# One group of x transposes in each quarter of a channel step, instead of two, one, one and none

**Profile.** How to read it: one execution, slowest core, us unless ns; L and a number is a source line. 1 busy time by engine, 2 the same in 40 slices (tenths; PEclk the granted TensorE clock), 3 DMA queues, 4 the chain that set the end, 5 groups by cost and what they waited for, 6 DMA issues and landing times.

```text
span 1828.5 us, 44315 instructions
## 1 busy us (share of the span) xinstructions
PE 1719.5 (94%) x12164; PEld 1691.2 (92%) x12164; DVE 1291.0 (71%) x3538; ACT 977.4 (53%) x2965; POOL 747.2 (41%) x1538
## 2 busy tenths in 40 slices
PE   2999999999999999999999999999999999999998
PEld 1999999999999999999999999999999999999998
DVE  6677776777766777767777767777667767677774
ACT  2555555555555555555555555555555555555553
POOL 5434433444344344344344434433434443443430
PEclk9999999999999999999999999999999999999999
DMA  2354554545455545545545454554554555455553
GB/s 79 118 173 158 180 169 168 179 157 179 158 178 172 165 171 169 175 161 177 171 166 178 160 178 174 164 179 163 173 176 163 176 166 173 161 177 170 167 178 127
DMA packets 72103, 302.83 MB, mean 166 GB/s; under 512 B 5513, under 2 KB 39322, under 8 KB 39450
## 3 DMA queue, kind: packets, MB, share of 16 engines
q1 hardware_dynamic: 72090, 302.67, 50.0%
HBM read 167.90 MB, written 134.75 MB: 166 GB/s over the span
## 4 chain that ended last, share of the span: by engine, by line
DMA 47%; PE 39%; DVE 7%; issue 4%; ACT 2%; SPq 2%; DVEq 0%; POOL 0%; ACTq 0%; POOLq 0%
DMA x<-in_x 31%; PE ps_y L793 29%; DMA out<-x 16%; PE ps_split L819 7%; PE ps_state L864 3%; DVE x L755 2%; DVE toeplitz_proj_k L685 1%; SPq L316 1%; ACT toeplitz_proj_k L487 1%; DVE red L570 1%; ACT state L521 1%; PE ps_split L811 0%; DVE lam_s L679 0%; DVE lam_f L677 0%; SPq L342 0%
## 5 line engine op out<-in xcount | busy, mean ns | idle before, releaser
L793 PE MATMUL ps_y<-readout_decay,state 128*128 128x384 f32 (+1 forms) x2688 | 659.2, 353 | 3.0 <-DVE state L748 2.9
L292 POOL TENSOR_TENSOR readout_decay<-fold,lam_s 128x128 fp32r<-128x128 f32 x254 | 98.2, 409 | 947.4 <-PE ps_y L793 947.4
L521 ACT ACTIVATE state<-ps_state 128x128 fp32r<-128x128 f32 x896 | 247.7, 276 | 384.7 <-PE ps_state L864 375.3
L755 DVE COPY_PREDICATED x<-mask,ps_y 128x256 f32<-128x256 uint8 x1024 | 450.2, 440 | 0.4 <-issue 0.4
L793 PEld LDWEIGHTS ps_y<-readout_decay,state 128*128 128x128 f32 x2688 | 423.4, 191 | 4.0 <-DVE state L748 4.0
L748 DVE TENSOR_TENSOR state<-ps_state,state 128x128 fp32r<-128x128 f32 x896 | 260.3, 291 | 223.9 <-ACT state L521 222.7
L515 ACT ACTIVATE state_t<-ps_y 128x128 f32<-128x128 f32 x896 | 248.4, 277 | 240.0 <-PE ps_y L793 240.0
L819 PE MATMUL ps_split<-ident,x 128*128 128x128 f32 x2048 | 293.9, 276 | 71.6 <-DMA x<-in_x 67.2
L819 PEld LDWEIGHTS ps_split<-ident,x 128*128 128x128 f32 x2048 | 241.8, 142 | 95.7 <-issue 80.0
L864 PE MATMUL ps_state<-ident,state_t 128*128 128x128 f32 x896 | 247.0, 276 | 1.5 <-ACT state_t L515 1.5
L793 PE MATMUL ps_y<-toeplitz_proj_k,u0hi 128*128 128x256 f32 (+2 forms) x1024 | 235.9, 313 | 5.6 <-issue 5.6
(11 more groups left out here) (144 smaller groups left out, 2610.5 us busy)
## 6 DMA issues: line engine op xcount, KB each, us to landing
x<-in_x SPq DMA_DIRECT2D x128, 1024.0 KB, 9.4
out<-x SPq DMA_DIRECT2D x127, 1024.0 KB
toeplitz_proj_k<-k_pad SPq DMA_DIRECT2D x256, 128.0 KB
k_pad<-toeplitz_proj_k SPq DMA_DIRECT2D x128, 4.0 KB
out<-x SPq DMA_DIRECT2D x1, 640.0 KB
out<-x SPq DMA_DIRECT2D x3, 128.0 KB
c_in<-in_L_cond_C SPq DMA_DIRECT2D x1, 64.0 KB
e_in<-in_L_cond_log_A_real SPq DMA_DIRECT2D x1, 32.0 KB
```

Source lines behind the costliest of these rows:

```text
L292: eng.tensor_tensor(QL[:, r, i, NQ:NQ + P].rearrange("p (a m) -> p a m", a=2), m, v[:, i, :, :], ALU.mult).then_inc(gen_ready, 1)
L521: eng.activation(S[:, pn % 4, 0, :], ps_state[pn % 2][:, 0:P], ACT.Copy).then_inc(s_hi, 1)
L755: eng.copy_predicated(x_sb[channel_place][:, cols], mask[:, cols], ps_y[number % 4][:, 0:CH]).then_inc(y_out, 1)
L793: ins = eng.matmul(dst, lhs[i == 2], rhs[i == 1], start=first and i == 0, stop=i == 2, skip_group_check=True)
```

**Starting point.**

| | before |
|---|---|
| time, median of 3 runs | 1827.32 us (1826.22 to 1827.46) |
| span of the profiled execution | 1828.5 us |
| granted TensorE clock | 1.000 |
| PE busy | 1719.5 us (94%) |
| PEld busy | 1691.2 us (92%) |
| DVE busy | 1291.0 us (71%) |
| ACT busy | 977.4 us (53%) |
| POOL busy | 747.2 us (41%) |
| chain of waits: DMA, PE, DVE | 47%, 39%, 7% of the span |
| of it the loads of x, the stores of x | 31%, 16% of the span |
| moved by DMA | 302.83 MB, mean 166 GB/s |

**Reference program.**

```python
mask = (jnp.arange(L) < length[:, None])          # (B, L)
u_m = u * mask[:, None, :]                        # u is x, (128, 128, 2048)
K = 2.0 * jnp.einsum('hn,hnl->hl', Cs, jnp.exp(dtA[:, :, None] * jnp.arange(L))).real
y = irfft(rfft(u_m, n=2 * L) * rfft(K, n=2 * L), n=2 * L)[..., :L]
y = (y + u_m * D[:, None]) * mask[:, None, :]
return x + y
```

**Change tried.** The tuple says which groups of x transposes stand in quarters 0, 1, 2 and 3 of a step. TensorE, ScalarE and VectorE all read it, so the transposes and both halves of the split move together. Their number, operands and order are as before, and so are the wait for the load of x and every other semaphore wait. Group 1 goes from quarter 0 to quarter 1, group 2 from 1 to 2, and group 3 from 2 to 3, where it stands on TensorE behind the state product of old chunk 7 and ahead of the matrices.

```diff
-        INPUT_GROUPS = ((0, 1), (2,), (3,), ())
+        INPUT_GROUPS = ((0,), (1,), (2,), (3,))
```

**Estimate beforehand.** The loop of load, compute and store through the x buffers was taken to bound the kernel; 1.17 us per four steps, 37 us in 32 rounds, less an estimated third returned, led to 1856 us (1836 to 1872).

**Effect.** The edit cost 2.1% of the run time.

The changed kernel takes 1865.70 us (1865.08 to 1866.22) against 1826.93 us: 1.0213 times the time before, 95% interval [1.0199, 1.0228], slower by 38.8 us. The profiled spans differ by a little less, 1863.8 against 1828.5 us.

The account below looks back on a forecast made before the run.

Parts of the forecast that it names:

- The x buffers' loop sets the end, though TensorE is 94% busy: Whole run: x load, TensorE, split, last output, store, next load form the bounding loop; TensorE waits 64 times, 67.2 us.
- The moved groups gain nothing on TensorE between the arrival of x and the matrices: TensorE, quarters 0 to 3: the same four groups stand between x's arrival and the matrices' end either way, so no gain.
- The split of group 3 makes the matrices' low part 0.36 us late, and 0.8 us where the decay scalars stand behind it: Quarter 3, VectorE: low part begins at 1.96 instead of 1.6 us; with decay scalars, one channel in four, about 3.05 instead of 2.2.
- 1.17 us in four steps: Waiting loop, including the decay-scalar channel: claimed added delay per four steps, 37 us in 32 rounds.
- A third of the 37 us comes back, as the load overlaps the next store less: Load of x that TensorE waits for: overlaps the next store a little less, returning an estimated third of the loss.
- The idle time in quarter 0 is absorbed by the wait for x: Quarter 0, other steps: without transposes covering the state's split, TensorE may idle 0.3 to 1 us, absorbed by the x wait.
- The other side: relieved engines bring the last output forward, 1805 us: Rival: spread groups relieve ACT and DVE, a third of x waits goes, 1805 us; chance of faster by over 0.2%: 0.07.

**Why the prediction was right.**

The prediction was 1856 us (1836 to 1872), slower; measured were 1865.7 us, slower by 38.8. **The main cause:** the split of x group 3 now stands ahead of the matrices' split in quarter 3, and the low part of the matrices comes 0.75 us later in one channel of the loop and 0.27 us later in the other. The store of x stands behind it, and so does the reload of the x buffer, the loop that TensorE waits on in every second step. Moving group 3 alone into quarter 3, with quarters 0 and 1 as before the change, took 1868.8 us, and 1863.3 in its one execution at full TensorE clock; thinning quarter 0 with group 3 kept in quarter 2 took 1827.6 us, the time before.

- *The x buffers' loop sets the end, though TensorE is 94% busy.* Right. Storing half of each channel, with no work taken from TensorE, brought the kernel before down 29.7 us and the changed one 31.1. One link was told too simply: the matrices' low part is followed by the last output, and that by the store. With the decay scalars in the channel it is SyncE that releases the store of x: it first issues the store of the matrices (0.64 us), and the last output is over 0.58 us before x's store is issued. The Trainium skill ("Perfetto Trace Analysis", section "Identifying the Most-Contended Engine") says that TensorE's matmul busy share is no good measure of how near a kernel is to its roofline. The traces agree as far as they go: 94% before, 93% after, and with the matrices put ahead of group 3 the same number of instructions took 60 us less than in the changed kernel.
- *The moved groups gain nothing on TensorE between the arrival of x and the matrices.* Right: 10.54 us before, 10.55 after, in the steps that wait.
- *The split of group 3 makes the matrices' low part 0.36 us late, and 0.8 us where the decay scalars stand behind it.* Right mechanism, slightly large: 0.27 us (1.17 to 1.44) and 0.75 us (1.78 to 2.53). The decay scalars were not hidden before either: ScalarE's pass ended at 902.88, they at 903.5, and the low part waited for them. With the decay scalars ahead of group 3's low part, 17.5 of the 38.8 us came back.
- *1.17 us in four steps.* The sum was met, partly by luck: 0.75 and 0.27 are 1.02 us. A third term of 0.15 us was not foreseen: in the other channel of the loop, a VectorE operation of the piece of the angle tables, between the matrices' low part and the last output, took 0.52 us instead of 0.28, and the one behind it gave back some of that (0.38 instead of 0.44).
- *A third of the 37 us comes back, as the load overlaps the next store less.* This step failed. Four steps grew from 55.58 to 56.66 us, by 1.08 of the 1.17 us: about a twelfth came back. The two loads of x in the loop took 9.21 and 8.97 us from issue to landing before, and 9.16 and 9.02 after: the same in sum. The stretch from store to load shrank by 0.04 and 0.14 us, no more. Without the discount the sum was 1864 us, 1.4 us off. With a third taken off it gives 1852 us, not the 1856 of the forecast, so the forecast took off less than its own reason says; both lie in the range, and a full third would have been 14 us off.
- *The idle time in quarter 0 is absorbed by the wait for x.* Right: with quarter 0 thinned alone, the wait for x fell from 67.2 to 38.7 us and the time stayed. In the changed kernel it hides the cause: the wait for x even fell, 67.2 to 64.5 us, though the loop had grown; with group 3 alone moved it reads 85.1 us. That the idle time is not what costs shows best with the matrices ahead of group 3: TensorE's weight loads still idle 29.8 us there ahead of the state's readout (36.3 in the changed kernel), and the time is 1805.8 us.
- *The other side: relieved engines bring the last output forward, 1805 us.* Not by this change: the low parts before the last output came later. That time was reached (1805.8 us) only with the matrices put ahead of group 3.

31 rounds of 1.08 us are 33 us, and the steps outside the steady part account for about 2 of the 35.3 us between the spans. The last 3.5 us lie between the spans' difference and that of the times. In the changed kernel the time of the profiled execution is 1.7 us over its span (1865.5 and 1863.8). If that holds for the kernel before, whose profiled execution has a span of 1828.5 us, that execution took about 1830.2 us (an estimate), 3.3 us above the median; why it was slower than the others stays open.

**What to carry to other kernels.**

Before evening out a schedule, find what releases a recycled buffer, here the matrices' low part and behind it the last output and SyncE's issue of the matrices' store, and count what each in-order engine does ahead of it. Work put in front costs, once per turn of the loop, the time by which it delays the release; this need not be its own length (here 0.75 and 0.27 us, for a low part of 0.69). The same group ahead of the matrices cost 38.8 us against the kernel before; behind them, the kernel was 22.5 us faster than before. The total of a wait does not measure its loop: it fell by 28.5 us with the time unchanged when only quarter 0 was thinned, and by 2.7 us when the loop grew. Move one piece at a time, and see which moves the time. Not tried was to issue the store of x ahead of the matrices' store on SyncE, which the chain of waits points to.

**What the runs showed of the hardware.**

VectorE's `scalar_tensor_tensor` of the piece of the angle tables takes 0.28 us when it starts first and 0.52 when GpSimd is already running. VectorE and GpSimd in the kernel before (VectorE starts first):

```profile
931.59 0.28 DVE L570 SCALAR_TENSOR_TENSOR red<-turns_r,ang 128x132 f32<-128x132 f32 x1
```

```profile
931.80 0.81 POOL L292 TENSOR_TENSOR readout_decay<-fold,lam_s 128x128 fp32r<-128x128 f32 x2 [8.78 <-PE ps_y L793]
```

And in the changed kernel (GpSimd starts first):

```profile
951.08 0.52 DVE L570 SCALAR_TENSOR_TENSOR red<-turns_r,ang 128x132 f32<-128x132 f32 x1
```

```profile
951.05 0.81 POOL L292 TENSOR_TENSOR readout_decay<-fold,lam_s 128x128 fp32r<-128x128 f32 x2 [8.50 <-PE ps_y L793]
```

In all 31 such channels of each trace it is 0.28 to 0.29 us before and 0.52 after. With the matrices put ahead of group 3 no GpSimd operation ran beside it, and it took 0.28 to 0.29 us in all 31. The Trainium skill ("SBUF — State Buffer", section "Summary: rules for kernel authors") says that where VectorE has two SBUF inputs and GpSimd reads SBUF, the one issued second is blocked until the first is done. The order of the starts agrees with this, and the ends nearly do: the first of the two GpSimd operations in that row ends 0.37 us after VectorE's start, and VectorE 0.15 us after it, which is less than the 0.28 us that it takes by itself. In the kernel before, the next VectorE operation of the same kind, which started 0.11 us behind a GpSimd one, took 0.44 us and also ended 0.15 us after it. No run moved GpSimd alone.

A store of half the bytes took 1.0 to 1.5 us off the stretch of 4.64 and 4.94 us between a store and the load behind it, far from half, and the loads of x landed 9.8 us after their issue in place of 9.4 (medians of the page). What made them later was not looked into.

TensorE's granted clock fell to half (0.50, 1.2 GHz) four times in the traced execution of the kernel with only group 3 moved, each time as TensorE came back from a wait for x of 1.89 to 2.19 us:

```profile
1507.55 1.96 PE L819 MATMUL ps_split<-ident,x 128*128 128x128 f32 x8 [2.19 <-DMA x<-in_x]
```

In those four steps the stretch from the first x transpose to the matrices took 12.1 us, against 10.5 in the others. Three waits of 1.88 to 1.92 us in the same trace had no such fall behind them. In the loop of the changed kernel the longest wait for x is 1.7 us, and the clock did not fall.
